# A fused decoder layer: heads 0 and 1 projected in the preparation, head s + 2 in slot s

## The chip, the core and the metric

One core of a Trainium2 chip runs the whole layer in one launch. The metric is the device time in microseconds. The engines are PE (TensorE, matmuls and transposes), DVE (VectorE), ACT (ScalarE), POOL (GpSimd) and SP (SyncE, which starts DMAs). Each has its own queue of instructions and runs it in order; an instruction waits where it needs a semaphore's count.

## The reference

`x` is 2048 tokens of 512. Three blocks are added to it in turn: an attention over a memory of 512 rows with 8 heads, a product with a context in rounded 8-bit values, and a feed-forward network. The change touches the attention:

```
Q = layernorm(hidden, g_state, b_state) @ Wq.T
K = (mn @ Wk.T)...;  V = (mn @ Wv.T)...          # mn = layernorm(memory)
xi = Q.reshape(B, S, H, hd).transpose(0, 2, 1, 3)
for _ in range(3):
    scores = einsum('bhsd,hnd->bhsn', xi, K) * beta
    w = entmax15(scores)
    xi = einsum('bhsn,hnd->bhsd', w, V)
out = xi... @ Wo.T
```

`entmax15` squares what of (score - max) / 2 lies over a threshold tau, with tau such that a row sums to 1. The kernel finds tau by a few steps instead of a sort.

## The kernel before

Everything here is in float32. `prepare` loads and transposes the weights, makes keys `kT` and values `v`, normalises x and writes it, transposed, as four quarters of 512 tokens (`scratch_zT`) to memory. Its work is a list of `jobs` (lines 198 to 207). Job number n is computed by PE into bank n % 8 (`fill`) and evicted by ACT for even n, by DVE for odd n (`empty`). PE takes the jobs in order. The projection of head 0 for the first quarter is job ("Q", 0), evicted into `xi`; the transposes ("z", q, c) of quarters 1 to 3 and the transposes of Wo come behind it. The SBUF tile `zT` holds two quarters, so quarter q is evicted only once quarter q - 2 has been written out (`zt_out`).

`attend` runs a software pipeline. One chain is one quarter, step and head: 4 x 3 x 8 = 96 chains, 4 tiles of 128 tokens each. Slot g starts chain g, and does the later stages of the chains before it:
- PE: `scores` of chain g (line 743; tiles 0 and 1, then 2 and 3, into two banks), the turns and `values` of chain g - 6, then `queries` (line 770), the projection of a head into the single bank `proj_ps`, then parts of the output.
- DVE: `take_scores` copies the score tiles to `X` and takes the maximum (line 1051), then come the statistics of tiles that POOL and ACT made (lines 1060, 1056) and many small operations on 4 to 16 columns, which move tau.
- POOL: `raise_to` (line 661) and, from slot 5, the weights (lines 676, 680).
- ACT: sums and clips of earlier chains; `take_query` (line 854) copies `proj_ps` to `xi`, at the head of ACT's slot g for what PE projected in slot g - 1, as long as g < 8.

Each engine goes through the slots in its own order, and nothing but the semaphores ties them. In the first quarter, slot s projects head s + 1 (`q_part`, line 78), which scores(s + 1) needs; scores(g) waits for g copies by `q_taken` (line 751). PE's `queries(g)` waits until ACT has copied all heads before (line 776), since there is one bank. From slot 14 on the next quarter's heads are projected in halves; this is a loop of 24 slots that runs three times. SP loads the next quarter's z into `zq` once the last projection of the present one is done (line 621). Slots 8 and later take `xi` from the values of the step before.

Of the kernel before, what the change touches and what calls it, by code (L numbers as in the profile page):

```python
# [26 lines left out]
DC = D // P  # L27
N, MD = 512, 256
NC, MC = N // P, MD // P
H, HD = 8, 128  # L30
# [18 lines left out]
PERIOD = STEPS * H  # L49
# [28 lines left out]
def q_part(slot):  # L78


    if slot < H - 1:
        return slot + 1, range(DC)
    n = (slot - QPROJ) % PERIOD
    if n < 2 * H and 1 <= (slot - QPROJ) // PERIOD + 1 < QUARTERS:
        return n // 2, range(DC // 2 * (n % 2), DC // 2 * (n % 2) + DC // 2)
    return None, range(0)


def q_head(slot):

    h, parts = q_part(slot)
    return h if DC - 1 in parts else None
# [23 lines left out]
def before(event, slot, trip=0, extra=0):  # L116

    n = sum(EVENTS[event](g) for g in range(slot))
    if isinstance(trip, int):
        return n + extra  # L120
    per = sum(EVENTS[event](g) for g in range(FIRST_LOOP, FIRST_LOOP + PERIOD))
    return trip * per + (n + extra)
# [37 lines left out]
def prepare(nc, io, res):  # L160

    with ExitStack() as ctx:
# [3 lines left out]
        def sem(name):  # L166
            return ctx.enter_context(nc.semaphore(name))
# [26 lines left out]
        bank_full, act_taken, dve_taken = sem("bank_full"), sem("act_taken"), sem("dve_taken")  # L194
# [3 lines left out]
        jobs = [("wk", c, g) for c in range(MC) for g in range(2)]  # L198
# [3 lines left out]
        jobs += [("V", n, g) for n in range(NC) for g in range(2)]  # L202
        jobs += [("wq", h) for h in range(H)]
        jobs += [("z", 0, c) for c in range(DC)]
        jobs += [("Q", 0)]
        jobs += [("z", q, c) for q in range(1, QUARTERS) for c in range(DC)]
        jobs += [("wo", h) for h in range(H)]
        place = {job: n for n, job in enumerate(jobs)}
# [93 lines left out]
        def empty(engine, n, job):  # L302

            kind = job[0]
            bank = banks[:, n % 8, :]
            scale = shift = None
            if kind == "wk":
                dst = wk_t[:, job[1], job[2] * 512:job[2] * 512 + 512]
            elif kind == "wv":
                dst = wvT[:, job[1], job[2] * 512:job[2] * 512 + 512]  # L310
            elif kind == "mem":
                dst, scale, shift = mT[:, job[1], :], gm[:, job[1]:job[1] + 1], bm[:, job[1]:job[1] + 1]
            elif kind == "wq":
                dst = res["wqT"][:, job[1], :, :].rearrange("p c m -> p (c m)")
            elif kind == "wo":
                dst = res["woT"][:, job[1], :]
            elif kind == "z":
                dst = zT[:, job[1] % 2, job[2], :]
                scale, shift = gx[:, job[2]:job[2] + 1], bx[:, job[2]:job[2] + 1]
            elif kind == "K":  # L320
                dst, scale = res["kT"][:, job[1], :], beta[:, job[1]:job[1] + 1]
            elif kind == "V":
                dst = res["v"][:, job[1], job[2] * 512:job[2] * 512 + 512]
            else:
                dst = res["xi"][:, job[1], :]
            if n % 2 == 0:
                if scale is None:
                    return nc.scalar.activation(dst, bank, ACT.Copy)
                return nc.scalar.activation(dst, bank, ACT.Identity, scale=scale, bias=0.0 if shift is None else shift)
            if scale is None:  # L330
                return nc.vector.tensor_copy(dst, bank)
            if shift is None:
                return nc.vector.tensor_scalar(dst, bank, scale, None, ALU.mult)
            return nc.vector.tensor_scalar(dst, bank, scale, shift, ALU.mult, ALU.add)

        def empties(engine, parity, kinds):
            for n, job in enumerate(jobs):
                if n % 2 != parity or job[0] not in kinds:
                    continue
                engine.wait_ge(bank_full, n + 1)  # L340
                if job[0] == "z" and job[1] >= 2:

                    if job[1] == 2:
                        engine.wait_ge(bank_full, place[("Q", 0)] + 1)
                    engine.wait_ge(zt_out[job[1] - 2], 16)
                empty(engine, n, job).then_inc(dve_taken if parity else act_taken, 1)

# [175 lines left out]
def attend(nc, io, res):  # L523

    kT, v, wqT, woT, xi = res["kT"], res["v"], res["wqT"], res["woT"], res["xi"]
    with ExitStack() as ctx:
# [3 lines left out]
        def sem(name):  # L530
            return ctx.enter_context(nc.semaphore(name))
# [43 lines left out]
        q_done, q_taken = sem("q_done"), sem("q_taken")  # L575
# [39 lines left out]
        @block.sync  # L615
        def _(sp):
            sp.dma_start(zq[:, :, :], io["zT"][0]).then_inc(zq_in, 16)
            for q in range(QUARTERS):
                if q + 1 < QUARTERS:

                    sp.wait_ge(q_done, H * (q + 1) - 1)
                    sp.dma_start(zq[:, :, :], io["zT"][q + 1]).then_inc(zq_in, 16)
                if q:

                    sp.wait_ge(o_taken, QT * q + 1)
                    sp.dma_start(io["x1"][q - 1], x1[:, :, :]).then_inc(x1_out, 16)
                    sp.wait_ge(x1_out, 16 * q)
                sp.dma_start(x1[:, :, :], io["x"][QN * q:QN * q + QN, :].rearrange(
                    "(t p) k -> p t k", p=P)).then_inc(x_in, 16)

            sp.wait_ge(turned, NC * (CHAINS - 4))
            sp.dma_start(res["context"], io["ctx"].rearrange("b (k p) n -> p (b k) n", p=P)).then_inc(ctx_in, 16)
            sp.wait_ge(turned, NC * CHAINS)
            for q in range(QUARTERS - 1):
                sp.dma_start(res["x1"][:, QT * q:QT * q + QT, :], io["x1"][q]).then_inc(x1_in, 16)
# [51 lines left out]
        def _(pe):  # L687
# [15 lines left out]
            def slot(g, trip):  # L703
                if active(g, 0):
                    scores(g, trip, range(0, 2))
                if active(g, VALUES):
                    turn(g, trip, 0)
                if active(g, 0):
                    scores(g, trip, range(2, QT))
                if active(g, VALUES):  # L710
                    turn(g, trip, 1)
                if active(g, VALUES):
                    values(g, trip)
                if q_part(g)[0] is not None:
                    queries(g, trip)
                k = o_half(g)
                if k is not None:
                    output_half(k, g, trip)

                if g == CHAINS + VALUES - 3:  # L720
                    last_output(0, range(0, 4))
                    last_output(1, range(0, 4))
                if g == CHAINS + VALUES - 2:
                    last_output(2, range(0, 4))
                if g == CHAINS + VALUES - 1:
                    for t in range(QT - 1):
                        last_output(t, range(4, 6))
                    last_output(QT - 1, range(0, 6))
# [14 lines left out]
            def scores(g, trip, tiles):  # L743

                c = g % H
                if tiles[0] == 0:
                    if g % PERIOD >= H:

                        pe.wait_ge(values_taken, before("values", g - 1, trip))
                    elif g:  # L750
                        pe.wait_ge(q_taken, trip * H + (g // PERIOD) * H + c)
                for t in tiles:
                    if g > 0 or t >= 2:
                        pe.wait_ge(scores_taken, before("scores", g, trip, t - 1))
                    pe.matmul(score_ps[:, t % 2, :], xi[:, c, t * P:(t + 1) * P], kT[:, c, :],  # L755
                              start=True, stop=True).then_inc(scores_done, 1)
# [13 lines left out]
            def queries(g, trip):  # L770

                h, parts = q_part(g)
                if parts[0] == 0:
                    pe.wait_ge(zq_in, trip * 16 + ((g - QPROJ) // PERIOD + 2) * 16)
                    if g:
                        pe.wait_ge(q_taken, before("qproj", g, trip))
                    if h == 0:

                        pe.wait_ge(o_taken, trip * QT + 1)
                for c in parts:  # L780
                    last = pe.matmul(proj_ps[:, 0, :], wqT[:, h, c, :], zq[:, c, :],  # L781
                                     start=c == 0, stop=c == DC - 1)
                if c == DC - 1:
                    last.then_inc(q_done, 1)
# [951 lines left out]
```

## Time and profile before

| | us |
|---|---|
| median of 3 runs | 1754.87 (1752.63 to 1756.46) |
| profiled execution | 1752.72 |
| its span | 1750.9 |
| preparation, up to the start of the attention stage | 0 to 83.5 |
| busy: DVE, PE, ACT, POOL | 1581.7, 1418.6, 1281.4, 1116.7 |
| granted TensorE clock, mean over the span | 0.913 |

The profile is of one execution. Times are from the span's start. "Idle before" names what released the engine at the end of that idle time. The granted clock is the share of TensorE's full clock: 1.00 is 2.4 GHz, 0.50 is 1.2 GHz.

### The profile page before, as it was taken

How to read it: one execution, taken by the hardware profiler on the slowest of the kernel's cores; microseconds unless marked ns; L12 is line 12 of the kernel's file. 1: busy time of each engine (PE TensorE's matmuls, PEld its weight loads, DVE VectorE, ACT ScalarE, POOL GpSimd, SP SyncE). 2: the span in 40 equal slices, each digit the busy share in tenths (PEclk: the TensorE clock that was granted, in tenths of full speed). 3: DMA queues.
4: the chain of work that ended last, by engine and by line, in shares of the span. 5: the costliest groups of instructions: out<-in, count | busy, mean ns of one | idle time of the engine just before them, and what ended most of it. 6: DMA issues, size and time to landing. Idle time of an engine off the chain costs nothing. (4 is left out here: it accounts for less than half of the span.)

```text
span 1750.9 us, 25669 instructions
## 1 busy us (share of the span) xinstructions
PE 1418.6 (81%) x4964; PEld 674.7 (39%) x4984; DVE 1581.7 (90%) x4696; ACT 1281.4 (73%) x2809; POOL 1116.7 (64%) x1956
## 2 busy tenths in 40 slices
PE   6776889999998999999899999988775042128998
PEld 3523334444454444455444445533332021113443
DVE  4667899999998999999899999999948989999887
ACT  2326899999997999999799999999864142445664
POOL 0035899999998999999799999999940420030000
PEclk9987999999999999999999999999888575558999
DMA  7200100000001000000100000000022103000000
GB/s 252 119 2 1 49 1 1 1 1 1 25 1 51 1 1 1 3 24 1 51 1 1 1 1 1 25 25 1 1 97 95 72 13 121 0 1 6 25 30 36
DMA packets 20969, 50.00 MB, mean 29 GB/s; under 512 B 3777, under 2 KB 6337, under 8 KB 18369
## 3 DMA queue, kind: packets, MB, share of 16 engines
q1 hardware_dynamic: 16576, 45.62, 7.0%
q10 hardware_dynamic: 4224, 2.66, 0.5%
q14 instruction: 126, 1.02, 0.2%
q8 instruction: 43, 0.70, 0.2%
HBM read 36.72 MB, written 11.53 MB: 28 GB/s over the span
## 5 line engine op out<-in xcount | busy, mean ns | idle before, releaser
L661 POOL TENSOR_SCALAR a_pooled<-X,a_tau 128x512 f32<-128x512 f32 x768 | 518.3, 690 | 0.1
L1060 DVE BATCH_NORM_STATS2 a_state<-a_pooled 128x6 f32<-128x512 f32 x768 | 501.4, 680 | 1.0 <-POOL a_pooled L661 1.0
L755 PE MATMUL a_score_ps<-kT,xi 128*128 128x512 f32 x768 | 403.4, 634 | 57.4 <-ACT xi L854 26.9
L766 PE MATMUL a_value_ps<-a_wT,v 128*128 128x512 f32 x768 | 359.0, 609 | 0.3
L1051 DVE TENSOR_SCALAR_CACHE_REDUCE X<-a_score_ps 128x512 f32<-128x512 f32 x384 | 259.4, 675 | 48.3 <-PE a_score_ps L755 36.8
L698 PE MATMUL a_turn_ps<-a_ident,X 128*128 128x128 f32 x1536 | 246.2, 285 | 48.7 <-POOL X L680 14.8
L821 ACT ACTIVATE a_summed<-X,a_ntau 128x512 f32<-128x512 f32 x384 | 274.4, 715 | 9.5 <-DVE a_ntau L980 5.7
L1056 DVE BATCH_NORM_STATS2 a_state<-a_clipped 128x6 f32<-128x512 f32 x384 | 263.0, 692 | 15.8 <-ACT a_clipped L812 15.8
L676 POOL TENSOR_SCALAR X<-X,a_ntau 128x512 f32<-128x512 f32 x384 | 259.4, 692 | 8.6
L698 PEld LDWEIGHTS a_turn_ps<-a_ident,X 128*128 128x128 f32 x1536 | 178.4, 144 | 201.4 <-issue 71.8
L826 ACT ACTIVATE a_summed<-a_summed 128x512 f32<-128x512 f32 x384 | 239.9, 625 | 6.6 <-issue 0.5
L812 ACT ACTIVATE a_clipped<-X,a_ntau 128x512 f32<-128x512 f32 x384 | 244.3, 707 | 0.0
L680 POOL TENSOR_SCALAR X<-X 128x512 f32<-128x512 f32 x384 | 225.9, 615 | 7.0
L755 PEld LDWEIGHTS a_score_ps<-kT,xi 128*128 128x128 f32 x768 | 136.1, 196 | 240.8 <-DVE X L1051 107.2
L848 ACT ACTIVATE a_wT<-a_turn_ps 128x1024 f32<-128x1024 f32 x192 | 193.4, 1008 | 45.0 <-PE a_turn_ps L698 35.9
L766 PEld LDWEIGHTS a_value_ps<-a_wT,v 128*128 128x128 f32 x768 | 136.0, 194 | 154.6 <-issue 101.6
L651 POOL TENSOR_TENSOR a_gate<-a_ones 128x4 f32<-128x4 f32 x384 | 76.7, 200 | 145.4 <-DVE a_ntau L980 89.5
L781 PE MATMUL a_proj_ps<-a_zq,wqT 128*128 128x512 f32 x248 | 115.4, 592 | 0.0
L1607 PE MATMUL f_turn_ps<-f_ident,kT 128*128 128x128 bf16 x192 | 24.4, 297 | 112.1 <-DVE kT L1504 104.7
L1458 POOL TENSOR_TENSOR raw<-raw,f_lnw 128x2048 f32<-128x2048 f32 x3 | 14.0, 4686 | 116.4 <-ACT raw L1400 116.4
L796 PE MATMUL a_proj_ps<-woT,a_xf 128*128 128x512 f32 x192 | 86.3, 592 | 0.0
L826 ACT ACTIVATION_READ_ACCUMULATOR a_summed<-a_summed 128x1 f32 x384 | 72.1, 188 | 0.0
(199 smaller groups left out, 1842.4 us busy)
## 6 DMA issues: line engine op xcount, KB each, us to landing
raw<-in_L_ffn_W_dram SPq DMA_DIRECT2D x8, 1024.0 KB, 5.1
X<-in_x_dram SPq DMA_DIRECT2D x4, 1024.0 KB, 18.6
scratch_zT<-p_zT SPq DMA_DIRECT2D x4, 1024.0 KB, 4.4
a_zq<-scratch_zT SPq DMA_DIRECT2D x4, 1024.0 KB, 4.8
a_x<-in_x_dram SPq DMA_DIRECT2D x4, 1024.0 KB, 5.3
X<-in_ctx_dram SPq DMA_DIRECT2D x1, 4096.0 KB, 13.5
out_dram<-f_result SPq DMA_DIRECT2D x16, 256.0 KB, 2.0
scratch_x<-a_x SPq DMA_DIRECT2D x3, 1024.0 KB, 4.2
```

The costliest lines, as they stand in the source:

```text
L661: pool.tensor_scalar(pooled[:, (n + t) % POOL_RING, :], X[:, (g - j) % H, t, :], HUGE, tau[:, g % 2, j - 1, t:t + 1], ALU.min, ALU.max).th ...
L676: pool.tensor_scalar(X[:, c, t, :], X[:, c, t, :], ntau[:, g % 2, 2, t:t + 1], 1.0, ALU.add, ALU.mult).then_inc(weights_added, 1)
L680: pool.tensor_scalar(X[:, c, t, :], X[:, c, t, :], HUGE, 0.0, ALU.min, ALU.max)\
L698: last = pe.transpose(turn_ps[:, n % 2, t * P:(t + 1) * P], X[:, c, t, n * P:(n + 1) * P], ident[:, :])
L755: pe.matmul(score_ps[:, t % 2, :], xi[:, c, t * P:(t + 1) * P], kT[:, c, :], start=True, stop=True).then_inc(scores_done, 1)
L766: last = pe.matmul(value_ps[:, 0, :], v[:, n, c * HD:(c + 1) * HD], wT[:, n, :], start=n == 0, stop=n == NC - 1)
L812: nc.scalar.activation(clipped[:, n % RING, :], X[:, (g - 4) % H, t, :], ACT.Relu, bias=ntau[:, g % 2, 1, t:t + 1]).then_inc(clip_done, 1)
L821: nc.scalar.activation(summed[:, :], X[:, (g - 3) % H, t, :], ACT.Relu, bias=ntau[:, g % 2, 0, t:t + 1], accum_out=late_sums[:, g % 2, t, ...
L826: nc.scalar.activation(summed[:, :], summed[:, :], ACT.Square, accum_out=late_sums[:, g % 2, t, 1:2]).then_inc(sum_steps, 1)
L1051: vec.tensor_scalar(X[:, g % H, t, :], score_ps[:, t % 2, :], 1.0, None, ALU.mult, ALU.max, accum_out=zmax[:, t:t + 1]).then_inc(scores_ta ...
L1056: vec.bn_stats(late_stats[:, t, :], clipped[:, (before("clip", g) + t) % RING, :]).then_inc(clip_used, 1)
L1060: vec.bn_stats(early_stats[:, (j - 1) * QT + t, :], pooled[:, (before("pool", g) + k) % POOL_RING, :])\
```

## The change

In the first quarter every projection moves one slot ahead. The preparation projects heads 0 and 1; slot s, for s from 0 to 5, projects head s + 2; slot 6 projects nothing. The counts that others wait for move with it: scores(g) waits for g - 1 copies, and SP for one projection less.

```diff
 def q_part(slot):
-    if slot < H - 1:
-        return slot + 1, range(DC)
+    if slot < H - 2:
+        return slot + 2, range(DC)
...
-        jobs += [("Q", 0)]
+        jobs += [("Q", h) for h in range(2)]
...
                     if job[1] == 2:
-                        engine.wait_ge(bank_full, place[("Q", 0)] + 1)
+                        engine.wait_ge(bank_full, place[("Q", 1)] + 1)
...
-                    sp.wait_ge(q_done, H * (q + 1) - 1)
+                    sp.wait_ge(q_done, H * (q + 1) - 2)
...
-                    elif g:
-                        pe.wait_ge(q_taken, trip * H + (g // PERIOD) * H + c)
+                    elif g > 1:
+                        pe.wait_ge(q_taken, trip * H + (g // PERIOD) * H + c - 1)
```

The queue of PE at the start of the attention stage, before: scores of slots 0, 1 and 2 (L755) with the projections (L781) of heads 1 and 2 between them.

```order
L755 MATMUL a_score_ps<-kT,xi 128x512 [waits a_ident_ready]
L755 MATMUL a_score_ps<-kT,xi 128x512
L755 MATMUL a_score_ps<-kT,xi 128x512 [waits scores_taken] x2
L781 MATMUL a_proj_ps<-a_zq,wqT 128x512 [waits zq_in]
L781 MATMUL a_proj_ps<-a_zq,wqT 128x512 x3
L755 MATMUL a_score_ps<-kT,xi 128x512 [waits scores_taken,q_taken]
L755 MATMUL a_score_ps<-kT,xi 128x512 [waits scores_taken] x3
L781 MATMUL a_proj_ps<-a_zq,wqT 128x512 [waits q_taken,zq_in]
L781 MATMUL a_proj_ps<-a_zq,wqT 128x512 x3
L755 MATMUL a_score_ps<-kT,xi 128x512 [waits scores_taken,q_taken]
```

The same place after the change; the projections are of heads 2 and 3.

```order
L755 MATMUL a_score_ps<-kT,xi 128x512 [waits a_ident_ready]
L755 MATMUL a_score_ps<-kT,xi 128x512
L755 MATMUL a_score_ps<-kT,xi 128x512 [waits scores_taken] x2
L781 MATMUL a_proj_ps<-a_zq,wqT 128x512 [waits zq_in]
L781 MATMUL a_proj_ps<-a_zq,wqT 128x512 x3
L755 MATMUL a_score_ps<-kT,xi 128x512 [waits scores_taken] x4
L781 MATMUL a_proj_ps<-a_zq,wqT 128x512 [waits q_taken,zq_in]
L781 MATMUL a_proj_ps<-a_zq,wqT 128x512 x3
L755 MATMUL a_score_ps<-kT,xi 128x512 [waits scores_taken,q_taken]
```

The order of the instructions is the same; scores of slot 1 have lost the wait on `q_taken`, and those of slot 2 wait for a smaller count.

DVE's queue near the end of the preparation, as a difference: it evicts banks into `v`, `wqT`, `zT` and, new, `xi`.

```order
 L331 COPY v<-p_banks 128x512 [waits bank_full] x4
 L331 COPY wqT<-p_banks 128x512 [waits bank_full] x4
-L334 TENSOR_SCALAR p_zT<-p_banks,p_gx,p_bx 128x512 [waits bank_full] x4
+L334 TENSOR_SCALAR p_zT<-p_banks,p_gx,p_bx 128x512 [waits bank_full] x2
+L331 COPY xi<-p_banks 128x512 [waits bank_full]
+L334 TENSOR_SCALAR p_zT<-p_banks,p_gx,p_bx 128x512 [waits bank_full] x2
 L334 TENSOR_SCALAR p_zT<-p_banks,p_gx,p_bx 128x512 [waits zt_out0,bank_full] x2
```

Head 1 goes to `xi` between the evictions of z's quarters 0 and 1. All later jobs move by one place, so those that ACT evicted are DVE's now, and the other way round; both keep the same number of z and Wo tiles.

## Rows read from the trace of the kernel before

**Rows 1.** The page, busy time of each engine, share of the span, instructions

```profile
PE 1418.6 (81%) x4964; PEld 674.7 (39%) x4984; DVE 1581.7 (90%) x4696; ACT 1281.4 (73%) x2809; POOL 1116.7 (64%) x1956
```

**Rows 2.** Windows: stretch, length, busy of PE, PEld, DVE, ACT, POOL, clock, DMA

```profile
128.20:134.50 6.30, 6.26 (x8) 2.61 (x9) 3.36 (x18) 0.00 (x0) 0.04 (x1) 0.55 0.00 0
134.50:138.20 3.70, 3.67 (x9) 1.33 (x7) 3.70 (x13) 3.55 (x10) 2.82 (x5) 1.00 0.00 0
130.36:147.10 16.74, 9.92 (x17) 3.94 (x17) 11.57 (x43) 9.20 (x24) 5.72 (x10) 0.70 0.00 0
204.21:216.06 11.85, 10.24 (x33) 4.35 (x34) 11.85 (x45) 10.93 (x27) 11.19 (x21) 1.00 0.01 1
```

**Rows 3.** Waits of DVE, 84 to 192 us: total, times, longest

```profile
DVE X L1051 <- PE a_score_ps L755: 34.6, 17, 4.9
```

**Rows 4.** Timeline of DVE, slots 1 to 7: start, us, operation, idle before

```profile
95.82 0.69 DVE L1051 TENSOR_SCALAR_CACHE_REDUCE X<-a_score_ps 128x512 f32<-128x512 f32 x1 [4.34 <-PE a_score_ps L755]
...
104.11 0.69 DVE L1051 TENSOR_SCALAR_CACHE_REDUCE X<-a_score_ps 128x512 f32<-128x512 f32 x1 [1.94 <-PE a_score_ps L755]
...
116.00 0.69 DVE L1051 TENSOR_SCALAR_CACHE_REDUCE X<-a_score_ps 128x512 f32<-128x512 f32 x1 [2.89 <-PE a_score_ps L755]
...
117.36 0.69 DVE L1051 TENSOR_SCALAR_CACHE_REDUCE X<-a_score_ps 128x512 f32<-128x512 f32 x1 [0.50 <-PE a_score_ps L755]
...
130.36 0.69 DVE L1051 TENSOR_SCALAR_CACHE_REDUCE X<-a_score_ps 128x512 f32<-128x512 f32 x1 [4.86 <-PE a_score_ps L755]
...
132.06 0.69 DVE L1051 TENSOR_SCALAR_CACHE_REDUCE X<-a_score_ps 128x512 f32<-128x512 f32 x1 [0.78 <-PE a_score_ps L755]
...
147.10 0.69 DVE L1051 TENSOR_SCALAR_CACHE_REDUCE X<-a_score_ps 128x512 f32<-128x512 f32 x1 [4.39 <-PE a_score_ps L755]
...
163.86 0.69 DVE L1051 TENSOR_SCALAR_CACHE_REDUCE X<-a_score_ps 128x512 f32<-128x512 f32 x1 [4.39 <-PE a_score_ps L755]
...
165.18 0.69 DVE L1051 TENSOR_SCALAR_CACHE_REDUCE X<-a_score_ps 128x512 f32<-128x512 f32 x1 [0.39 <-PE a_score_ps L755]
...
180.09 0.69 DVE L1051 TENSOR_SCALAR_CACHE_REDUCE X<-a_score_ps 128x512 f32<-128x512 f32 x1 [4.26 <-PE a_score_ps L755]
```

**Rows 5.** Timeline of PE: scores of slots 1 to 4, and a projection

```profile
94.66 3.90 PE L755 MATMUL a_score_ps<-kT,xi 128*128 128x512 f32 x8 [0.69 <-ACT xi L854]
...
102.94 3.90 PE L755 MATMUL a_score_ps<-kT,xi 128*128 128x512 f32 x8 [0.95 <-ACT xi L854]
...
113.88 5.35 PE L755 MATMUL a_score_ps<-kT,xi 128*128 128x512 f32 x8 [3.60 <-ACT xi L854]
119.07 3.60 PE L781 MATMUL a_proj_ps<-a_zq,wqT 128*128 128x512 f32 x8
128.24 6.50 PE L755 MATMUL a_score_ps<-kT,xi 128*128 128x512 f32 x8 [5.58 <-ACT xi L854]
```

**Rows 6.** Timeline of ACT: the copies of heads 4 and 5 to xi

```profile
127.61 0.58 ACT L854 ACTIVATE xi<-a_proj_ps 128x512 f32<-128x512 f32 x1
...
144.36 0.58 ACT L854 ACTIVATE xi<-a_proj_ps 128x512 f32<-128x512 f32 x1
```

**Rows 7.** Timeline: one small DVE operation in slots 5 and 9, POOL in 9

```profile
147.79 0.17 DVE L965 TENSOR_TENSOR a_state<-a_root,a_quart 128x8 f32<-128x8 f32 x1
...
204.89 0.63 DVE L965 TENSOR_TENSOR a_state<-a_root,a_quart 128x8 f32<-128x8 f32 x1
...
204.81 2.71 POOL L661 TENSOR_SCALAR a_pooled<-X,a_tau 128x512 f32<-128x512 f32 x4
```

**Rows 8.** Timeline, end of the preparation: PE, ACT, SP's queue

```profile
66.10 3.67 PE L277 MATMUL p_banks<-p_zT,wqT 128*128 128x512 f32 x8 [1.10 <-DVE p_zT L334]
69.61 7.15 PE L253 MATMUL p_banks<-p_ident,X 128*128 128x128 f32 x64
...
77.05 1.45 ACT L329 ACTIVATE p_zT<-p_banks,p_bx,p_gx 128x512 f32<-128x512 f32 x2 [2.97 <-DMA scratch_zT<-p_zT]
...
83.51 0.32 SPq L617 DMA_DIRECT2D a_zq<-scratch_zT  x1
```

## The prediction

> **What bounds the kernel now.** I read the page's busy rows first: DVE is busy 1581.7 of 1750.9 us, more than any other engine [rows 1]. I then cut the attention stage into its slots, from one first `take_scores` of DVE to the next. In a late slot DVE is busy 11.85 of 11.85 us; in slot 4 it is busy only 11.57 of 16.74 us [rows 2]. So a settled slot is DVE's, and an early one is not. The waits of DVE up to 192 us name what it waits for: 34.6 us in 17 waits for the scores of PE [rows 3]. The timeline of DVE gives them one by one, with the slot each belongs to [rows 4]. Behind each of them stands PE, idle until ACT has put a query head into `xi` [rows 5], and ACT does this (L854) at the very end of its sums of the slot [rows 6]. In words: DVE ends slot g, ACT ends its sums of slot g about 2 us later and only then copies head g + 1 out of `proj_ps`, PE only then begins scores(g + 1), and DVE waits for all of it. The query itself had been ready for long: its four matmuls follow scores(g) at once.
>
> **The change, part by part.** Slots 0 to 5 now project heads 2 to 7, and heads 0 and 1 come from the preparation. The wait of scores(g) on `q_taken` is for g - 1 copies, so on the copy that ACT makes at the head of its slot g - 1, not of slot g. I go slot by slot; times are relative to the start of the attention stage, which itself moves (last term).
>
> Slot 0 keeps its order: head 2 is projected where head 1 was. PE was idle 0.69 us before scores(1) at 94.66, waiting for the copy [rows 5]. That wait goes; the projection in front of it stays, since scores(1) is queued behind it. Gain 0.69 us. The 3.65 us that are left of DVE's 4.34 us are the projection's.
>
> Slot 1: the same with 0.95 us before scores(2) at 102.94 [rows 5]. Gain 0.95 us. DVE still waits 1.94 - 0.95 = 1.0 us.
>
> Slot 2: PE was idle 3.60 us before scores(3) at 113.88 [rows 5], so from 110.28. Without the wait its first tile, 1.16 us later at the pace of slot 1 (94.66 to 95.82 [rows 4, 5]), is there at 111.44, before DVE ends slot 2 at 116.00 - 2.89 = 113.11 [rows 4]. All of the 2.89 us go. What is late next is DVE itself.
>
> Slot 3: DVE waits 0.50 us inside it and 4.86 us after it [rows 4]. PE was idle 5.58 us before 128.24 [rows 5], from 122.66; a first tile at the low clock (2.12 us, 128.24 to 130.36) is there at 124.8, DVE ends at 125.50. Gain 5.36 us.
>
> Slots 4 and 5: 0.78 inside (shown for slot 4; slot 5's is the same) and 4.39 after each [rows 4], 5.17 us each. Slot 6: 0.39 + 4.26 = 4.65 us. Slot 7: 0.78 us, as in slots 4 and 5.
>
> The sum of these is 0.69 + 0.95 + 2.89 + 5.36 + 2 x 5.17 + 4.65 + 0.78 = 25.7 us. It is an upper bound: it holds if a slot lasts what DVE works in it, 11.57 us in slot 4. A settled slot lasts 11.85 us [rows 2], and the two rows of L965 say why: this operation on 8 columns takes 0.17 us in slot 5 and 0.63 us in slot 9, when a `pooled` tile of POOL's `raise_to` is under way at the same moment (it begins at 204.81) [rows 7]. From slot 4 on POOL will stand closer to DVE than it did. If slots 4 to 7 all last 11.85 us, their gains are 16.74 - 11.85 = 4.89, 16.76 - 11.85 = 4.91 (147.10 to 163.86 [rows 4]), 16.23 - 11.85 = 4.38 (163.86 to 180.09) and about 0.42 (the slot from 180.09 is followed by no wait, and lasted 12.27 us): 14.6 us, and with the 9.9 us of slots 0 to 3 together 24.5 us. I take this end, since settled slots are the nearest rows.
> The Trainium skill has a rule for this place ("SBUF — State Buffer", Who interferes with whom): a DVE instruction with two SBUF inputs and a GpSimd one that reads SBUF exclude each other for a whole instruction. The trace agrees: 0.63 against 0.17 us for the one operation of the slot whose two inputs (`root`, `quart`) both lie in SBUF. By the rule the sum would stand at the 24.5 us end, without it at 25.7.
>
> The new order has one more wait: queries(g) needs `q_taken` of the copy at the head of ACT's slot g, and scores(g + 1) are queued behind it on PE. That copy comes 14.0 - 11.85 = 2.2 us or less after DVE begins slot g (ACT's sums end at T + 14.0 in slot 4: 130.36 to 144.36 [rows 4, 6], T + 13.2 without the 0.78 us of PE's), when PE has tiles 2 and 3 of scores(g) before it anyway. As a loop over two slots: 13.2 + 0.6 (copy) + 3.6 (queries, [rows 5]) + 1.2 to 2.1 (first tile) = 19 us, 9.7 us a slot. Slots 4 to 7 need 11.85, so it is covered by 2 us a slot; slots 2 and 3 last 9.0 us, but their ACT work is shorter (in slot 2 two small roots, in slot 3 it ends at 127.61 [rows 6], T + 11.1 without the wait). I cost it at nothing, at most 1.4 us.
>
> Slot 6 also loses its query matmuls on PE, as head 7 moved to slot 5; PE was not the bound of a settled slot, and its 3.6 us there are worth nothing of their own. The load of the next quarter's z (SP waits for 6 copies' projections instead of 7) still has from slot 5 to slot 14. POOL has no wait on queries.
>
> **The preparation** pays. Job ("Q", 1) puts eight more matmul halves on PE before the transposes of z's second quarter. Job ("Q", 0) took from 66.10 to 69.61, where the transposes start [rows 8]: 3.5 us. Behind it is a chain that nothing shortens: second quarter of `zT` evicted, written out by SP, its landing frees `zT` for the fourth (ACT idles until 77.05 for that DMA [rows 8]), the fourth written out, and the stage ends when it has landed, which is where SP begins to load `zq` at 83.51. So the price is 3.5 us. The lower bound is 0, if the DMA waits had slack, which the idle of ACT and DVE before 77.05 excludes for the most part; the upper is 3.5 + 0.69 (DVE's copy of the new head to `xi`) = 4.2 us. DVE and ACT swap their turns in the jobs behind it, four and four as before.
>
> **Sum.** -24.5 + 3.5 = -21.0 us. The profiled execution took 1752.72 us (span 1750.9), so 1731.7 us; against the median of 1754.87, which lies 2.2 us above it, 1733.9. I say 1733. From slot 8 on the slots are DVE's with no idle, so the gain passes through to the end unchanged: nothing in the later program is bound to a clock time of the start.
>
> **Rivals.**
> 1. *TensorE's clock.* PE stands at 0.55 (1.2 GHz for nearly all of it) while it computes scores(4), after 5.6 us of idleness, and at 1.00 in the projection behind it [rows 2]. If the denser slots did not bring it up, PE would need 6.3 + 2 x 3.6 = 13.5 us a slot: against 9.0 in slots 2 and 3 (2 x 4.5) and 11.85 in 4 and 5 (2 x 1.65) 12.3 us are lost again; -24.5 + 12.3 + 3.5 gives 1744 to 1746. Against it: the idle before each scores group, after which the clock was low, is what the change removes, and a PE that is the bound is never idle. What stays of idleness in slots 3 to 5 is the time by which 7.3 us of PE work at full clock are shorter than a slot. 7 in 100. The Trainium skill ("TensorE: Matmul & The Clock Gate", What you observe and What's actually happening) has the low clock as the default that only activity lifts; with PE the bound it would be lifted, which speaks against this rival; the 1.00 in the projections agrees.
> 2. *ACT's sums become the loop.* If the two-slot loop above came out at 13.5 rather than 9.7 us a slot, slots 4 and 5 would save 3.3 each instead of 4.9, and slots 2 and 3 as good as nothing of their 8.3: 11.5 us less gain, of which I would expect half, so 1737 to 1744. 4 in 100.
> 3. *Slower: the copy still holds the scores.* If PE's scores(g + 1) in fact went on waiting for ACT's end of slot g (the counts of `q_taken` amounting to the same copy, or another signal of ACT's end, such as the thresholds, standing right behind it), slots 2 to 7 would keep their length. Only slots 0 and 1 would give 1.6 us against 3.5 us in the preparation: +1.9 us, 1756.8. It decides as soon as the first take of slots 3 to 7 stays 4 us behind DVE's last operation. Against it: counting copies, scores(g) waits for g - 1 of them, and `take_query(g - 2)` makes that one; and DVE has two further inputs there, `scores_taken` and `tau_started`, both its own and earlier. 3 in 100.
>
> **Numbers.** Forecast as above 86 in 100: 1733, its own range 1730 to 1736 (gain 20.3 to 22.2 us and the spread of the runs before, 1752.6 to 1756.5). The range that I give goes further up, to 1739, towards rivals 1 and 2. A change under 0.2% (3.5 us) can't be told from none here. Faster by more: 0.96 (the forecast and rivals 1 and 2, less 0.01 for a rival 2 that takes all); within: 0.02 (that 0.01, and half of rival 3 as measured); slower: 0.02.
>
> **What would show it.** The profile after should have the attention stage starting near 87.0 instead of 83.5 us; DVE's 34.6 us of waits for PE's scores before slot 8 down by 25.7 to some 9 us, all in slot 0 and before slots 1 and 2; first takes of slots 3 to 8 9 to 12 us apart; L854 no longer releasing PE before any score matmul; L965 at 0.63 us already from slot 6; and slot 8 beginning 21 us earlier, with the same distance from there to the end. I would be wrong if the gaps before slots 4 to 7 stayed, if PE's granted clock stood near 0.5 in the projections, or if the preparation grew by more than 4.2 us.

## The result, and the profile after

| | before | after |
|---|---|---|
| median, us | 1754.87 (5 runs, 1752.63 to 1756.46) | 1722.37 (5 runs, 1721.74 to 1727.66) |
| profiled execution, us | 1752.72 | 1727.66 |
| its span, us | 1750.9 | 1725.8 |
| attention stage begins, us | 83.7 | 87.3 |

The ratio is 0.9825, with a 95% interval of 0.9809 to 0.984: the changed kernel is 31 us faster by the ratio and 32.5 us by the medians, not 21. Five more runs of the same kernel gave 1721.81 us (1720.02 to 1723.02), ratio 0.981 [0.9796, 0.9823], and a second profile (span 1721.2 us) that fits the median better than the first, which was of the slowest of its runs. Where a sum is made below, it is made with the second one. In the table, the attention stage begins with DVE's first instruction of it, 0.2 us after SP's load of `zq`.

The page after, busy time of each engine; it answers to [rows 1]:

```profile
PE 1418.3 (82%) x4984; PEld 668.0 (39%) x4984; DVE 1586.9 (92%) x4697; ACT 1278.2 (74%) x2808; POOL 1113.5 (65%) x1956
```

The busy times hardly move: DVE's grows by 5.2 us, the others' fall by 0.3 to 3.2 us. DVE has one instruction more (the copy of head 1), ACT one less. The time went out of the idle time of DVE. Its waits from 84 to 175 us after (total, times, longest) answer to [rows 3]:

```profile
DVE X L1051 <- PE a_score_ps L755: 8.8, 7, 3.4
DVE a_state L910 <- PEq L162: 2.7, 1, 2.7
DVE a_fall L962 <- ACT a_quart L841: 0.2, 1, 0.2
```

34.6 us have become 8.8. In the timeline of DVE after, only the first takes of slots 1 and 2 still wait; the first takes of slots 3 to 7 that follow begin without idle time. They answer to [rows 4]:

```profile
98.85 0.69 DVE L1051 TENSOR_SCALAR_CACHE_REDUCE X<-a_score_ps 128x512 f32<-128x512 f32 x1 [3.39 <-PE a_score_ps L755]
...
105.92 0.69 DVE L1051 TENSOR_SCALAR_CACHE_REDUCE X<-a_score_ps 128x512 f32<-128x512 f32 x1 [0.72 <-PE a_score_ps L755]
...
115.12 0.67 DVE L1051 TENSOR_SCALAR_CACHE_REDUCE X<-a_score_ps 128x512 f32<-128x512 f32 x1
...
123.92 0.67 DVE L1051 TENSOR_SCALAR_CACHE_REDUCE X<-a_score_ps 128x512 f32<-128x512 f32 x1
124.83 0.16 DVE L962 SCALAR_TENSOR_TENSOR a_fall<-a_root,a_state 128x8 f32<-128x8 f32 x1 [0.22 <-ACT a_quart L841]
124.91 0.42 DVE L965 TENSOR_TENSOR a_state<-a_root,a_quart 128x8 f32<-128x8 f32 x1
...
135.86 0.68 DVE L1051 TENSOR_SCALAR_CACHE_REDUCE X<-a_score_ps 128x512 f32<-128x512 f32 x1
136.53 0.17 DVE L965 TENSOR_TENSOR a_state<-a_root,a_quart 128x8 f32<-128x8 f32 x1
...
147.24 0.67 DVE L1051 TENSOR_SCALAR_CACHE_REDUCE X<-a_score_ps 128x512 f32<-128x512 f32 x1
147.91 0.62 DVE L965 TENSOR_TENSOR a_state<-a_root,a_quart 128x8 f32<-128x8 f32 x1
...
159.07 0.67 DVE L1051 TENSOR_SCALAR_CACHE_REDUCE X<-a_score_ps 128x512 f32<-128x512 f32 x1
```

Slots 2 to 6 last 9.20, 8.80, 11.94, 11.38 and 11.83 us (differences of the first takes). PE after, where [rows 5] showed it idle behind L854: it now waits only for DVE to free a bank.

```profile
121.11 1.02 PE L755 MATMUL a_score_ps<-kT,xi 128*128 128x512 f32 x2
122.88 1.13 PE L755 MATMUL a_score_ps<-kT,xi 128*128 128x512 f32 x2 [0.74 <-DVE X L1051]
124.66 1.13 PE L755 MATMUL a_score_ps<-kT,xi 128*128 128x512 f32 x2 [0.66 <-DVE X L1051]
126.05 1.13 PE L755 MATMUL a_score_ps<-kT,xi 128*128 128x512 f32 x2 [0.27 <-DVE X L1051]
127.01 3.60 PE L781 MATMUL a_proj_ps<-a_zq,wqT 128*128 128x512 f32 x8
130.45 1.02 PE L755 MATMUL a_score_ps<-kT,xi 128*128 128x512 f32 x2
```

The first two rows are scores(4), tiles 0 and 1; tile 0 is there before DVE begins slot 4 at 123.92, tile 1 is ready at 124.01. Then come tiles 2 and 3, the projection of head 6, and tile 0 of scores(5), ready more than 4 us before it is taken at 135.86. The windows of PE's clock in slot 4 and in slot 9 (columns as in [rows 2]):

```profile
124.90:136.00 11.10, 7.43 (x16) 2.54 (x15) 11.10 (x42) 8.83 (x23) 6.09 (x12) 0.95 0.00 1
192.40:204.20 11.80, 10.23 (x33) 4.34 (x32) 11.80 (x44) 10.89 (x27) 11.11 (x21) 1.00 0.01 2
```

The clock stood at 0.70 in slot 4 before, and is 0.95 there now; DVE is busy all of both windows. The end of the preparation after answers to [rows 8]:

```profile
66.25 7.11 PE L277 MATMUL p_banks<-p_zT,wqT 128*128 128x512 f32 x16 [1.10 <-DVE p_zT L334]
...
73.19 7.15 PE L253 MATMUL p_banks<-p_ident,X 128*128 128x128 f32 x64
...
80.67 1.45 ACT L329 ACTIVATE p_zT<-p_banks,p_bx,p_gx 128x512 f32<-128x512 f32 x2 [3.44 <-DMA scratch_zT<-p_zT]
...
87.13 0.32 SPq L617 DMA_DIRECT2D a_zq<-scratch_zT  x1
```

The two projections start where the one started (66.25 against 66.10), and every row behind them stands 3.6 us later than before: the whole price of the second projection.

That makes 21.5 us at slot 8 (DVE's `start_tau` of slot 8 at 201.94 before, 180.44 after). The price of the preparation is in it: from the start of the attention stage to that point the slots take 25.1 us less (118.25 before, 93.13 after). The rest came where the prediction had looked for nothing: at two points, 38 and 62 slots into the stage, where the loop of 24 slots jumps back to its head. The waits of DVE before, 192 to 1250 us, "issue" being idle time that no semaphore ends:

```profile
DVE X L1051 <- issue: 11.0, 2, 5.5
DVE a_state L1056 <- ACT a_clipped L812: 3.6, 5, 1.6
DVE X L1051 <- PE a_score_ps L755: 2.2, 6, 0.4
```

and after, 175 to 1225 us:

```profile
DVE X L1051 <- issue: 4.3, 2, 2.2
DVE a_den L1023 <- ACT a_root_l L833: 2.2, 2, 1.1
```

The slots of the two jumps, from one `start_tau` to the next, lasted 19.04 and 19.31 us before and last 15.40 and 15.32 us after, where most others last 11.8. With the second profile the whole difference of the spans is 1750.9 - 1721.2 = 29.7 us: 21.6 at slot 8, 7.7 at the jumps, 0.8 behind the attention stage, and -0.3 in the other slots.

### The profile page after: what moved, and what is told of

Its sections match the earlier page's. It is cut to its first block and busy times, and to the rows that moved or that the text cites. A ratio compares the mean times of both kernels' runs of the same rounds, so it can differ in the third digit from the quotient of the medians.

```text
span 1725.8 us, 25687 instructions
## 1 busy us (share of the span) xinstructions
PE 1418.3 (82%) x4984; PEld 668.0 (39%) x4984; DVE 1586.9 (92%) x4697; ACT 1278.2 (74%) x2808; POOL 1113.5 (65%) x1956
## 5 line engine op out<-in xcount | busy, mean ns | idle before, releaser
L755 PE MATMUL a_score_ps<-kT,xi 128*128 128x512 f32 x768 | 397.1, 621 | 31.6 <-DVE X L1051 24.2
L755 PEld LDWEIGHTS a_score_ps<-kT,xi 128*128 128x128 f32 x768 | 131.4, 191 | 213.6 <-DVE X L1051 118.2
L781 PE MATMUL a_proj_ps<-a_zq,wqT 128*128 128x512 f32 x240 | 112.6, 595 | 0.0
L1618 PE MATMUL f_up_ps<-X,wqT 128*128 128x512 bf16 x256 | 73.8, 415 | 0.0
```

## The experiments

Two theories for the cheaper jumps. **Place of the code:** the DVE program before the loop has one instruction more, the copy of head 1; counted from the start of the program as built, DVE's loop of 1755 instructions begins at instruction 651 instead of 650, and where it begins decides how long DVE stands after a jump. **Timing:** the new order changed how the engines stand to each other when they reach the jump. And for the early slots: the wait, or the new places of the projections themselves.

### b_dve1: the kernel before, DVE's loop one instruction further on

```diff
+        fill = sb("a_fill", [P, 1, QT])
...
+            for _ in range(1):
+                vec.memset(fill[:, _, :], 1.0).then_inc(cleared, 1)
-            vec.wait_ge(cleared, 6)
+            vec.wait_ge(cleared, 6 + 1)
```

> The kernel before with one more instruction of DVE: a memset of a 128x4 tile at the start of the attention stage, so DVE's loop of 24 slots begins one instruction further on in its program, as it does in the changed kernel. Nothing else differs. Theory (place of the code): where DVE jumps back to the head of the loop it stands idle 5.5 us twice in the kernel before and 2.2 us twice in the changed one, because the loop stands one instruction further on. Then this kernel shows 2.2 us twice, and is 6 to 8 us faster than before: about 1747. Rival (timing): the jump costs less because the engines arrive at it in another phase to each other, which only the new order of the projections brings. Then this kernel shows 5.5 us twice and its time is before's within 2 us.

Measured: 1747.22 us (1746.46 to 1749.75), ratio 0.9961 [0.9948, 0.9974]. DVE's waits from 195 to 1240 us:

```profile
DVE X L1054 <- issue: 4.7, 2, 2.4
DVE X L1054 <- PE a_score_ps L756: 2.1, 6, 0.4
DVE a_den L1026 <- ACT a_root_l L834: 1.6, 2, 0.8
```

A memset that nobody needs makes the old kernel 7 us faster. The slots of the jumps last 15.37 and 15.30 us, as after, and it was forecast so. Here the order of the projections is the old one, so the timing theory is out. The memset also brings one more small tile; b_prep below shows the short jumps without it. The place decides.

### a_dvem1: the changed kernel, DVE's loop where it stood before

```diff
-        early_sums, late_sums = sb("a_early_sums", [P, W, 2]), sb("a_late_sums", [P, 2, W, 2])
+        sums = sb("a_sums", [P, 3, W, 2])
+        early_sums, late_sums = sums[:, 0, :, :], sums[:, 1:3, :, :]
...
-            for tile in (state, root_l, ntau[:, :, :, :], early_sums[:, :, :], late_sums[:, :, :, :]):
+            for tile in (state, root_l, ntau[:, :, :, :], sums[:, :, :, :]):
...
-            vec.wait_ge(cleared, 6)
+            vec.wait_ge(cleared, 5)
```

> The changed kernel with one instruction of DVE less at the start of the attention stage (two tiles of sums are parts of one and are cleared by one memset), so DVE's loop stands where it stands in the kernel before. Theory (place of the code): the idle at the two jumps is back at 5.5 us each, and the time 6 to 8 us over the changed kernel's, about 1729. Rival (timing): the jumps stay at 2.2 us and the time at about 1722.

Measured: 1732.67 us (1729.84 to 1735.67), ratio 0.9883 [0.9868, 0.9897]. The waits of DVE, 175 to 1225 us:

```profile
DVE X L1052 <- issue: 11.0, 2, 5.5
DVE X L1052 <- PE a_score_ps L756: 2.1, 6, 0.4
DVE a_state L1057 <- ACT a_clipped L813: 2.1, 2, 1.5
```

One instruction less, and the 11.0 us are back, with the wait for ACT behind them. Against the changed kernel it is 10 us slower in the medians, where 6 to 8 were forecast; the profiles account for 6.7 of them at the jumps (18.25 + 19.16 against 15.37 + 15.30 us), and their spans differ by no more than 6.8 us. The profile is of the shortest of the four runs (1729.84, 1730.76, 1734.58, 1735.67 us), so the other 3 us lie in runs without a profile, and what they are stays open.

### a_dve1: the changed kernel, one instruction further on again

The edit of b_dve1, made to the changed kernel.

> The changed kernel with one more DVE instruction (a memset of a 128x4 tile), so its loop begins one instruction further on again. Theory (a border of what is loaded at once lies right behind the old place, so 650 is the worst place and all places behind it are good): the jumps stay near 2.2 us each and the time at 1722 to 1723. Rival (every second place is good, as with an alignment to two instructions): 5.5 us again and 1730.

Measured: 1722.79 us (1721.68 to 1723.9), ratio 0.9815 [0.9802, 0.9828]. The idle of DVE at the jumps is 2.17 and 2.10 us. So 650 is bad, 651 and 652 are good: a border, not an alternation of every second place.

### a_wait: the changed kernel with the old wait of the scores

```diff
-                    elif g > 1:
+                    elif g:
-                        pe.wait_ge(q_taken, trip * H + (g // PERIOD) * H + c - 1)
+                        pe.wait_ge(q_taken, trip * H + (g // PERIOD) * H + (min(c, H - 2) if g < H else c - 1))
```

> The changed kernel with the old wait: scores of slots 1 to 7 wait for as many copies of heads as in the kernel before (slot 7, for which there is none more, for 6). The projections still run one slot ahead. Theory (the wait on ACT's copy is the whole gain of the early slots): DVE waits 30 us or more for scores in slots 1 to 7 again (slot 7 keeps its gain), slot 8 begins at about 196 us instead of 171, and with the cheaper jumps of the changed kernel the time is about 1754.9 + 3.5 - 7.6 - 4 = 1747. Rival (the early slots gained by the new place of the projections themselves): DVE's waits stay near 9 us and the time under 1730.

Measured: 1744.56 us (1743.65 to 1749.9), ratio 0.9951 [0.9939, 0.9964]. The timeline of DVE has the rows of before back, shifted by 4 us:

```profile
99.78 0.69 DVE L1051 TENSOR_SCALAR_CACHE_REDUCE X<-a_score_ps 128x512 f32<-128x512 f32 x1 [4.34 <-PE a_score_ps L755]
...
108.06 0.69 DVE L1051 TENSOR_SCALAR_CACHE_REDUCE X<-a_score_ps 128x512 f32<-128x512 f32 x1 [1.94 <-PE a_score_ps L755]
...
119.95 0.69 DVE L1051 TENSOR_SCALAR_CACHE_REDUCE X<-a_score_ps 128x512 f32<-128x512 f32 x1 [2.88 <-PE a_score_ps L755]
...
134.51 0.69 DVE L1051 TENSOR_SCALAR_CACHE_REDUCE X<-a_score_ps 128x512 f32<-128x512 f32 x1 [4.86 <-PE a_score_ps L755]
```

The idle times before the first takes of slots 1 to 6 are those of [rows 4] to 0.01 us. `start_tau` of slot 8 stands at 201.42 us instead of 180.44. So the count in this one wait is worth 21 us in slots 1 to 6, and there the new places of the projections alone are worth nothing. Slot 7 is not tested: only six copies are made in the attention stage, so its scores can't wait for a seventh, and its first take has no idle time here either, where it had 4.26 us before. That is what pays for the preparation and keeps slot 8 from coming later than before (201.42 against 201.94 us). The forecast of 1747 us was 2.4 us too high.

### b_prep: the kernel before with the second projection in the preparation

```diff
-        jobs += [("Q", 0)]
+        jobs += [("Q", h) for h in range(2)]
...
-                        engine.wait_ge(bank_full, place[("Q", 0)] + 1)
+                        engine.wait_ge(bank_full, place[("Q", 1)] + 1)
```

> The kernel before with the preparation of the changed one: head 1 is projected there too, and once more in slot 0 as before (the second result replaces the first). DVE has one more instruction ahead of its loop by this, the copy of head 1. Theory: the attention stage begins 3.6 us later (83.7 to 87.3), the slots up to 8 are unchanged, and the jumps of DVE cost 2.2 instead of 5.5 us if the place of the code decides: 1754.9 + 3.6 - 7.6 = 1751. Rival (timing decides the jumps): 5.5 us twice, 1758.5.

Measured: 1750.10 us (11 runs, 1748.89 to 1753.35), ratio 0.9978 [0.9969, 0.9987]. The stage begins at 87.05 us, DVE idles 2.23 and 2.41 us at the jumps. Part of the change that could only cost time makes the kernel faster, because its copy moves DVE's loop. Against b_dve1, which has the same place, it is 2.9 us slower: the price of the projection.

### a_again: the changed kernel once more

> The changed kernel once more, beside its variants. Theory: about 1722, so 10 us under the variant with one DVE instruction less; of these 10 us the profile of the jumps accounts for 7 to 8, and a second profile shows whether the end of the program (from DVE's last start of a tau to the end, 502.8 us in the first profile, which was also the slowest of its runs by 4 us) is 498 us as a rule. Rival: the end is the same 502.8 us in this profile, and the missing 4 us lie elsewhere.

Measured: 1721.81 us. The stretch from DVE's last `start_tau` to the end of the span is 499.85 us, where it was 502.8 in the first profile and 500.6 before. The theory held in kind, though not to its 498 us: that stretch differs by 3 us between two executions of this kernel, and the first profile was the longer one. Over all thirteen profiles of this study it lies between 499.4 and 506.0 us.

### b_unroll and a_unroll2: both kernels with no jump

```diff
-            for g in range(FIRST_LOOP):
-                slot_program(g, 0)
-            with engine.Fori(0, LOOPS) as trip:
-                for g in range(FIRST_LOOP, FIRST_LOOP + PERIOD):
-                    slot_program(g, trip)
-            for g in range(FIRST_LOOP + PERIOD * LOOPS, CHAINS + VALUES):
+            for g in range(CHAINS + VALUES):
                 slot_program(g, 0)
```

> The kernel before with the slots of all quarters written out, so that no engine jumps back in the attention stage. Beside the changed kernel written out the same way, this is the change with the jumps taken away from both. Theory (the forecast's sum of the early slots and the preparation was right, and the 8 to 10 us that it missed are the jumps): the two differ by 21 us, and this kernel is 11 to 12 us faster than before, 1742 to 1744. Rival (the missed gain lies in the settled slots): they differ by 28 us or more, as the looped ones do.

> The changed kernel with all slots written out, once more, beside the kernel before with them written out. Theory: 21 us faster than that one; 1716 to 1722, in two groups as the load of Wv at the start lands at 19 or at 22 us. Rival: 28 us faster.

Measured: 1742.62 us (1738.89 to 1744.59) and 1721.99 us (1716.14 to 1723.5), ratios 0.9939 [0.9925, 0.9953] and 0.9814 [0.9798, 0.983]. The difference is 20.6 us, so the rival's 28 is out. With the jumps taken from both sides the change is worth about what its own sum said. In the two profiles, `start_tau` of slot 8 comes 22.4 us earlier (182.41 against 204.85), and the stretch behind the attention is 3.7 us longer (503.2 against 499.5); that the medians meet the 21 us of the sum so closely is in part luck.

### a_unroll: the changed kernel written out, an earlier set of runs

> The changed kernel with the slots of all four quarters written out instead of a loop of 24 slots run three times; no engine jumps back in the attention stage. The same work in the same order. Theory: DVE's 2.2 us and the wait of 1.1 us for ACT's root behind them go at both jumps, 6 to 7 us, so 1716; slots of 11.83 us as before. Rival: the engines now have to load all instructions once (DVE 4755 instead of 3392), and the loading is late somewhere, as idle time of DVE released by nothing: slower than 1722.

Measured: 1721.61 us (1715.97 to 1722.94), ratio 0.9796 [0.9779, 0.9814]; the looped kernel beside it 1721.81. The theory was right on the jumps and wrong on the median. The slots of the jumps last 12.50 and 12.51 us, 5.7 us less together, and DVE's idle in the loop is gone. But the preparation ends 3.1 us later (90.23 instead of 87.13). The loads stand in SP's queue like this, in the repeat of this kernel:

```profile
2.50 3.31 SPq L229 DMA_DIRECT2D p_wv<-in_L_attn_Wv_dram  x1
5.84 12.34 SPq L226 DMA_DIRECT2D X<-in_x_dram  x3
```

In the looped kernels the three loads of x take SP 9.98 us to issue and the first eviction of Wv's transposes by DVE starts at 21.1 to 21.3 us (nine profiles); in the written-out ones it takes 12.34 us, and that eviction starts at 23.9 to 24.2 us (four profiles). Why a longer program makes the first loads slower was not tried. Nor is it shown that every run pays this: two of the five runs took 1716.0 and 1716.6 us, the time that was forecast, and the other three 1721.6 to 1722.9; the profile is of the 1722.94 one. a_unroll2 had one such run (1716.14), and no profile is of any of them.

### a_prep: both projections behind the transposes of z's second quarter

```diff
-        jobs += [("Q", h) for h in range(2)]
-        jobs += [("z", q, c) for q in range(1, QUARTERS) for c in range(DC)]
+        jobs += [("z", 1, c) for c in range(DC)]
+        jobs += [("Q", h) for h in range(2)]
+        jobs += [("z", q, c) for q in range(2, QUARTERS) for c in range(DC)]
```

> The changed kernel with both projections of the preparation behind the transposes of z's second quarter instead of before them. Theory (the chain of the preparation is second quarter of z evicted, written out, fourth evicted, written out): the second quarter's DMA begins some 7 us earlier, the fourth's eviction is then bound by PE and the third quarter, and the stage ends 3 to 4 us earlier than in the changed kernel, at 83 to 84 us: 1719. Rival: the eviction of the third and fourth quarter move close together and their two DMAs end no earlier than before: 1722.

Measured: 1722.58 us (1718.3 to 1724.44), ratio 0.9814 [0.9798, 0.983], not to be told from the changed kernel beside it. In the profile the stage does begin at 83.3 us, 3.8 us earlier, and this profiled execution (1718.91) was 4 us faster than that of the changed kernel (1723.02):

```profile
65.94 12.42 SPq L236 DMA_DIRECT2D scratch_zT<-p_zT  x4
66.58 7.03 PE L278 MATMUL p_banks<-p_zT,wqT 128*128 128x512 f32 x16
...
83.14 0.32 SPq L618 DMA_DIRECT2D a_zq<-scratch_zT  x1
```

But three of its five runs were at 1722.6 to 1724.4. The saving in the preparation is seen, that it reaches the end in every run is not.

### a_best: written out, with that order of jobs

The edits of a_unroll and a_prep together.

> The changed kernel with the slots written out and with both projections of the preparation behind the transposes of z's second quarter. Theory (the two savings are of separate parts and add): the attention stage begins at 83.3 us or, with a late Wv, 86 to 87, the jumps are gone, and the time is 3 to 4 us under the written-out kernel with the old order of jobs: 1713 to 1718. Rival (the preparation's end is set by the DMAs that land late anyway): no faster than that kernel.

Measured: 1716.67 us (1711.07 to 1720.58), ratio 0.9784 [0.9768, 0.98], beside 1721.99 us, ratio 0.9814 [0.9798, 0.983], for the written-out kernel alone; 1713 to 1718 was forecast. The stage begins at 86.2 instead of 90.0 us. This is the fastest kernel of the study, 5 us under the changed one and 36 to 38 us under the kernel before.

## Why the prediction was wrong

Point by point, by its own steps:

- *What bounds the early slots.* Right. The waits of DVE for scores fell by 25.8 us (forecast 25.7), no score matmul waits for L854 any more, and a_wait shows that in slots 1 to 6 the count in the wait holds the whole gain.
- *Slots 0 and 1.* Idle of 3.65 and 1.0 us forecast before the first takes of slots 1 and 2, 3.39 and 0.72 measured.
- *Slots 2 to 7.* Forecast 9.0, 9.0 and four times 11.85 us. Measured 9.20, 8.80, 11.94, 11.38, 11.83, 11.83. Slot 5 was 0.4 us shorter: its L965 took 0.17 us, in slot 6 0.62. In slot 4 it took 0.42, and DVE waited 0.22 us for ACT just before. L965 ends when POOL's tile of 0.67 us does: at 125.33 and 148.53 us, where POOL's tiles (four in 2.7 us, from 123.28 and from 147.82) end at 125.29 and 148.49. The Trainium skill has this rule ("SBUF — State Buffer", Who interferes with whom): such an operation and POOL's shut each other out for a whole instruction. The trace agrees: the price is what is left of POOL's tile, so 0.46 us is one phase of it and no constant.
- *The preparation.* 3.5 us forecast, 3.6 measured in the profiles (b_prep against b_dve1, by the medians: 2.9).
- *Sum up to slot 8.* -24.5 + 3.5 = -21.0 forecast, -21.5 measured (-25.1 + 3.6); between the profiles of the two written-out kernels, -22.4.
- *The rivals.* None came about. PE's clock in slot 4 rose from 0.70 to 0.95.
- *"From slot 8 on the slots are DVE's with no idle, so the gain passes through to the end unchanged."* This step failed. It was not so that DVE had no idle from slot 8 on: the waits of before list 11.0 us in two waits that no semaphore ends, at the two jumps of the loop. The prediction has no term for them, and so took them for the same in both kernels. The change adds one instruction in front of DVE's loop, the very copy whose 0.69 us the prediction weighed as duration, and with it moves the loop over a border: -7.7 us at the jumps, a term that the sum does not have. b_dve1 (7 us for a needless memset) and a_dvem1 (10 us lost for one memset less, 6.7 of them seen at the jumps) show it from both sides.
- *The forecast's place.* The sum was set against the profiled execution of before and came to 1731.7, the median of before would have given 1733.9; 1721.8 + 7.7 (the jumps) is 1729.5, so 2 to 4 us more are open. The profiles can't close this: their spans differ by 29.7 us, the medians by 32.5 to 33.1, and no profile shows the rest. The stretch behind the attention differs by 6.6 us over thirteen profiles, and by 3 us between two of one kernel; which part of it is of a kernel and which of an execution stays open.

For the jump itself, the Trainium skill has a rule ("Runtime: NRT & Kernel Launch", Instruction fetch mechanics): instructions are fetched ahead in blocks of 256, in sequence alone, and a taken branch to a block that is not there has to wait for its fetch. The trace agrees in kind: DVE idles 2.1 to 2.5 us after a jump wherever its loop stands at 651 or 652, ACT 4.4 us, and nothing where the slots are written out. If a border lies between 650 and 651, the loop's head at 650 is the last instruction of its block and the jump needs two blocks, one after the other; that would explain 5.5 against 2.2 us. By the runs it is a border between 650 and 651; that it is one of such blocks was not tried, which would take a shift by a whole block. Two things speak for caution. Blocks of 256 counted from the start of the program as built have no border there (512 and 768 are the nearest), so the explanation needs a start of the count that no run shows. And the body has 1755 instructions in every looped kernel, so the loop's last instruction moved together with its first: the runs don't tell which of the two has to stand clear of a border.

## What to carry to other kernels

When an idle time has a chain behind it through three engines, ask which link waits by its place in a queue and not by its data: here the projected head lay in the bank for up to 6 us (from 138.2 to 144.4 for head 5) before ACT copied it, and one count in one wait was worth 21 us. And before a gain is called passed on, look for the waits of the bounding engine that nothing releases: at this loop's jump they depend on where in DVE's program the loop stands, so that a single instruction added or dropped before it, on that engine, moved the time by several microseconds and could be taken for the effect of the change. To compare two versions of a kernel that loops, compare them with the loop written out as well, or with the loop's head at the same place.

## What the runs showed of the hardware

- One instruction before a loop changed DVE's idle time after each jump back between 5.5 us (head at 650, two kernels) and 2.1 to 2.5 us (head at 651 or 652, seven profiles), in both kernels and both ways. The rows, before and after:

```profile
554.96 0.69 DVE L1051 TENSOR_SCALAR_CACHE_REDUCE X<-a_score_ps 128x512 f32<-128x512 f32 x1 [5.49 <-issue]
```

```profile
530.63 0.69 DVE L1051 TENSOR_SCALAR_CACHE_REDUCE X<-a_score_ps 128x512 f32<-128x512 f32 x1 [2.19 <-issue]
535.60 0.17 DVE L1023 SCALAR_TENSOR_TENSOR a_den<-a_root_l,a_late_sums 128x8 f32<-128x8 f32 x1 [1.07 <-ACT a_root_l L833]
```

- ACT idles after the jump too, 4.3 us before and 4.3 to 4.4 after (its loop stands at 296 and 295). With DVE's stall cut, ACT is the one that comes late: the wait of 1.07 us for its root is new.

```profile
533.98 1.02 ACT L848 ACTIVATE a_wT<-a_turn_ps 128x1024 f32<-128x1024 f32 x1 [4.39 <-issue]
```

- The same program can settle into two paces. In slots 32, 34 and 36, which carry projections and parts of the output at once, the first profile of the changed kernel has 12.52, 12.52, 12.52 us and L965 at 0.43 and 0.70 us by turns; the second has 11.97, 12.52 and 11.97 us and L965 at 0.17, 0.44 and 0.64 us. Neither kernel nor input differs; what tips it was not found.
- Writing 72 slots out instead of looping cost 3 us in the preparation, in the profiles of all four runs of that kind, with a slower issue of the first loads. It took back half of what the jumps gave.
